# Int32 weights converted inside paced transfers, one token difference for both mixes, and a second fetch of x as bf16

## The edit

Four things change. (1) In the fronts DVE computes the difference of neighbouring tokens once, for `mk`, keeps it in eight buffers (`ddf`), and `mr` reads it. (2) The int32 tiles are no longer converted on GpSimd: each is one transfer from `wi` to `wt` that converts on its way, issued by GpSimd in the fronts given by `TURNS` and after them, and, ahead of the attention, held until a named evacuation or addition is done (`pace`). (3) The bf16 copies of x for the first statistics of chunks 1 to 7 come from memory, in two transfers per chunk, instead of from ACT or GpSimd. (4) The 15 resident tiles are written to memory in front 2, not front 1.

```diff
...
 NF32 = 29
-PREP = [2 * t + h for t in list(range(15)) + list(range(29, 65)) for h in range(2)]
-CAST = range(15, 29)
 FIRST = 30
+CASTS = {"front": list(range(15, 17)) + list(range(29, 65)), "mid": list(range(17, 29))}
 STAGES = 6
...
         spread(k, a + 2 * h + 1, a + 3 * h) + [(b, [("hs", m, 1)])]
+TURNS = (0, 0, 2, 8, 6, 6, 6, 5)
...
                 ins.append((at, [("pc", i)] + prep_next(i)))
-        if m == 1:
+        if m == 2:
             ins += spread([("ps", t) for t in range(FIRST // 2)], 1, 185)
...
         ins.append((58, [("xl", "mid", 0)]))
-    if m in (4, 5):
-        ins.append((60, [("ct", CAST[m - 4])]))
+    lo = sum(TURNS[:m])
+    ins += spread([("ct", t) for t in CASTS["front"][lo:lo + TURNS[m]]], 20, 190)
     ins += [(max(after_value(dt), 113 if m == 0 else 96), [("lc", ("b", m), dt)])
...
     ins += spread(ln_norm(b, 2), 10, 20)
+    ins += spread([("ct", t) for t in CASTS["front"][sum(TURNS):]], 30, 230)
     ins += spread(qkv0(7), 60, 108)
...
     if 0 < m < 7:
-        ins += [(p, [("ct", CAST[2 * m + h])]) for h, p in ((0, 240), (1, 480))]
+        ins += [(p, [("ct", CASTS["mid"][2 * m - 2 + h])]) for h, p in ((0, 240), (1, 480))]
     if m < 7:
...
-PREPS = (4, 8, 8, 8, 11, 11, 11, 11)
 def build_order():
-    assert FIRST + sum(PREPS) == len(PREP)
     dense = []
     for m in range(8):
-        body = front(m)
-        first = FIRST + sum(PREPS[:m])
-        prep = [("pc", i) for i in range(first, first + PREPS[m])]
-        body = put(body, spread(prep, 64, 190) if m < 4 else spread(prep, 4, 190))
-        dense += body
+        dense += front(m)
     dense += m1_alone(0)
...
         self.cast_former, cf = {}, None
+        self.pace, grew = {}, None
         for i, it in enumerate(self.order):
...
                     cf = a[0]
-                    self.hold["cast", a[0]] = ("pool" if not early else "act"
-                                               if a[0][0] == "a" and a[0][1] else "dve")
+                    self.hold["cast", a[0]] = ("dma" if a[0][0] == "a" and a[0][1] else
+                                               "pool" if not early else "dve")
                     self.hold["sq", a[0]] = "pool" if merged else "act"
-                self.bump("cast_" + self.hold["cast", a[0]], ("cast",) + a)
+                if self.hold["cast", a[0]] != "dma":
+                    self.bump("cast_" + self.hold["cast", a[0]], ("cast",) + a)
+                elif a[1] % 4 == 0:
+                    self.bump(f"cast_dma{a[1] // 4}", ("cast",) + a, 16)
+                else:
+                    self.ev["cast", a[0], a[1]] = self.ev["cast", a[0], a[1] // 4 * 4]
                 self.bump("sq_" + self.hold["sq", a[0]], ("sq",) + a)
...
                 self.bump("ka_" + self.hold["ka", a[0], a[1]], ("ka", a[0], a[1]))
+                grew = ("ka", a[0], a[1])
             elif k == "fr" and a[2]:
...
                 self.bump("xadd", ("xadd", a[0], a[1]))
+                grew = ("xadd", a[0], a[1])
                 L = ("b", a[0]) if a[0] < 8 else ("d", a[0] - 8)
...
             elif k == "pc":
-                j = a[0] - FIRST
                 self.bump("pc_" + self.prep_engine(a[0]), it)
-                if j >= 0:
-                    self.bump(f"pl_pool{j % 2}", ("pl", a[0]), 16)
-                    self.bump(f"ps_pool{j % 2}", ("ps", a[0]), 16)
             elif k == "ct":
-                self.bump(f"ct{a[0] - CAST[0]}", it, 16)
+                self.bump(f"ct{a[0]}", it, 16)
+                self.pace[a[0]] = grew if i < self.first else None
             elif k == "pl":
...
-        return "pool" if i >= FIRST or i % 2 == 0 else "act"
+        return "pool" if i % 2 == 0 else "act"
...
         P.yb = [at(f"yb{b}", [128, 2, CC, 512], BF16, xo + 16384 * b) for b in range(2)]
-        P.xbf = [at(f"xbf{i}", [128, 512], BF16) for i in range(CC)]
+        P.xbfs = at("xbf", [128, CC, 512], BF16)
+        P.xbf = [P.xbfs[:, i, :] for i in range(CC)]
         P.xsq = [at(f"xsq{i}", [128, 512], BF16) for i in range(CC)]
...
                    for i, n in enumerate(("q0", "k0", "v0"))}
-        P.pst = [at(f"pstp{i}", [128, 1024], F32, z2 + 20480 + 4096 * i) for i in range(2)]
-        P.pbf = [at(f"pbfp{i}", [128, 1024], BF16, z2 + 28672 + 2048 * i) for i in range(2)]
+        P.ddf = [at(f"ddf{i}", [128, 512], BF16, z2 + 20480 + 1024 * i) for i in range(CC)]
         P.k1 = [at(f"k1_{i}", [128, T], BF16, z2 + 4096 * i) for i in range(CC)]
...
     if k == "pl":
-        t, h, before = PREP[i] // 2, PREP[i] % 2, prep_before(i)
+        t, h, before = i // 2, i % 2, prep_before(i)
         if before is not None:
...
         P.tile_seen[t] = True
-        if t in CAST:
-            e.wait_ge(*P.at("ct", t))
-        elif t < FIRST // 2:
+        if t < FIRST // 2:
             e.wait_ge(S["kept"], P.count["kept"])
         else:
-            for h in range(2):
-                e.wait_ge(*P.at("ps", PREP.index(2 * t + h)))
+            e.wait_ge(*P.at("ct", t))
     if k >= RING:
...
         e.wait_ge(*P.at("ls", P.cast_former[L], cc))

-def act_cast(e, P, L, cc):
-    if P.cast_former[L]:
-        e.wait_ge(*P.at("ls", P.cast_former[L], cc))
-    e.wait_ge(*P.at("xr", L, cc))
-    e.activation(out=P.xbf[cc], in_=P.x[residency(L)][:, cc, :], func=AF.Identity
-                 ).then_inc(P.sem("cast", L, cc), 1)
...
             e.wait_ge(*P.at("ys", F - 10))
-    i = cc % 2
-    if i in P.dd_free:
-        e.wait_ge(*P.at(*P.dd_free[i]))
-    P.dd_free[i] = (k, F, cc)
     before = P.xnf[:, cc, 0:512]
-    n = link(P, e.tensor_tensor(out=P.dd[i], in0=P.xnf[:, cc, 1:513], in1=before,
-                                op=OP.subtract))
-    e.wait_ge(P.s["dv"], n)
+    dd = P.ddf[cc] if F < 8 else P.dd[cc % 2]
+    if F >= 8:
+        if cc % 2 in P.dd_free:
+            e.wait_ge(*P.at(*P.dd_free[cc % 2]))
+        P.dd_free[cc % 2] = (k, F, cc)
+    elif k == "mk" and F:
+        e.wait_ge(*P.at("mr", F - 1, cc))
+    if F >= 8 or k == "mk":
+        n = link(P, e.tensor_tensor(out=dd, in0=P.xnf[:, cc, 1:513], in1=before,
+                                    op=OP.subtract))
+        e.wait_ge(P.s["dv"], n)
+    else:
+        e.wait_ge(*P.at("mk", F, cc))
     dst, mu = (P.xk, P.muk) if k == "mk" else (P.xr, P.mur)
-    e.scalar_tensor_tensor(out=dst[:, cc, :], in0=P.dd[i], scalar=mu[:, cc:cc + 1], in1=before,
+    e.scalar_tensor_tensor(out=dst[:, cc, :], in0=dd, scalar=mu[:, cc:cc + 1], in1=before,
                            op0=OP.mult, op1=OP.add).then_inc(P.s[k], 1)
...
             e.wait_ge(*P.at("st0", 7, n))
-        for i in (len(PREP) - 2, len(PREP) - 1):
-            e.wait_ge(*P.at("ps", i))
+        e.wait_ge(*P.at("mr", 7, 7))
     elif ht == 0 and G >= 8 and G % 4 == 0:
...
         elif k == "ct":
-            e.dma_start(out=P.d["wt"][a[0]], in_=P.d["wf"][a[0]]).then_inc(P.sem(*it), 16)
+            pool_turn(e, P, a[0])
         elif k == "lc":
...

-def pool_load(e, P, i):
-    d, t, h = P.d, PREP[i] // 2, PREP[i] % 2
-    j = i - FIRST
-    cols = slice(h * 1024, h * 1024 + 1024)
-    if t < NF32:
-        src, dst = d["wf"][t, :, cols], P.pst[j % 2]
-    else:
-        src, dst = d["wi"][t - NF32, :, cols], P.pst[j % 2].bitcast(I32)
-    e.dma_start(out=dst, in_=src).then_inc(P.s[f"pl_pool{j % 2}"], 16)
 def pool_prep(e, P, i):
-    if i < FIRST:
-        e.wait_ge(*P.at("pl", i))
-        e.tensor_copy(out=stay_half(P, i), in_=P.raw[prep_slot(i)]).then_inc(P.s["pc_pool"], 1)
-        return
-    j = i - FIRST
-    if j == 0:
-        pool_load(e, P, i)
-        pool_load(e, P, i + 1)
-    t, h = PREP[i] // 2, PREP[i] % 2
-    src = P.pst[j % 2] if t < NF32 else P.pst[j % 2].bitcast(I32)
     e.wait_ge(*P.at("pl", i))
-    if j >= 2:
-        e.wait_ge(*P.at("ps", i - 2))
-    e.tensor_copy(out=P.pbf[j % 2], in_=src).then_inc(P.s["pc_pool"], 1)
-    e.wait_ge(*P.at("pc", i))
-    if i + 2 < len(PREP):
-        pool_load(e, P, i + 2)
-    e.dma_start(out=P.d["wt"][t, :, h * 1024:h * 1024 + 1024], in_=P.pbf[j % 2]
-                ).then_inc(P.s[f"ps_pool{j % 2}"], 16)
+    e.tensor_copy(out=stay_half(P, i), in_=P.raw[prep_slot(i)]).then_inc(P.s["pc_pool"], 1)

+def pool_turn(e, P, t):
+    if P.pace[t]:
+        e.wait_ge(*P.at(*P.pace[t]))
+    src = P.d["wf"][t] if t < NF32 else P.d["wi"][t - NF32]
+    e.dma_start(out=P.d["wt"][t], in_=src).then_inc(P.sem("ct", t), 16)

+def pool_fetch(e, P, L, cc):
+    for i in range(cc, cc + 4):
+        e.wait_ge(*P.at("ls", P.cast_former[L], i))
+    e.dma_start(out=P.xbfs[:, cc:cc + 4, :], in_=P.d["x_in"][L[1]][:, 512 * cc:512 * cc + 2048]
+                .rearrange("p (k f) -> p k f", f=512)).then_inc(P.sem("cast", L, cc), 16)
...
     src = P.x[residency(L)][:, cc, :]
+    if P.hold["cast", L] == "dma" and cc % 4 == 0:
+        pool_fetch(e, P, L, cc)
     if P.hold["cast", L] != "pool" and P.hold["sq", L] != "pool":
```

(39 more changed lines are left out.)

## The computation

```python
def layernorm(x): return (x - mean(x)) / sqrt(var(x) + 1e-5)
def ffn0(x):                       # RWKV channel mix, dim 1024
    prev = shift_by_one_token(x)   # zeros for the first token
    xr = mu_r * x + (1 - mu_r) * prev
    xk = mu_k * x + (1 - mu_k) * prev
    return sigmoid(xr @ W_r.T) * (square(relu(xk @ W_k.T)) @ W_v.T)
def attn0(x):                      # left half of the channels, 16 heads of 32
    q, k, v = (x[..., :512] @ W.T for W in (Wq, Wk, Wv))
    return softmax(q @ k.T / 8) @ v @ Wo.T + bo
def attn1(x):                      # one head of 1024, causal, softmax over the query axis
    ...
def ffn1(x):                       # hidden 3072, int32 weights times 1/127
    return (silu(x @ wg.T) * (x @ wu.T)) @ wd.T

# x: (16, 2048, 1024) float32
x = x + 0.5 * ffn0(layernorm(x)); x = x + attn0(layernorm(x)); x = x + 0.5 * ffn0(layernorm(x))
x = x + 0.5 * ffn1(layernorm(x)); x = x + attn1(layernorm(x)); x = x + 0.5 * ffn1(layernorm(x))
```

## Baseline

| what | value |
| --- | --- |
| time, median of 3 runs | 4566.32 us (lowest 4561.81) |
| profiled execution | 4566.24 us, span of its slowest core 4564.6 us |
| PE / DVE / ACT / GpSimd busy over the span | 91% / 46% / 43% / 15% |
| 120 to 180 us: PE, DVE, ACT, GpSimd busy | 38.42, 34.19, 26.14, 24.02 us of 60, clock 0.74, DMA share 0.91 |
| 300 to 360 us: the same | 52.33, 35.33, 29.97, 0.00 us of 60, clock 0.89, DMA share 0.41 |
| 700 to 800 us: the same | 88.98, 50.18, 84.37, 46.73 us of 100, clock 1.00, DMA share 0.76 |
| `wt<-wf` transfers (float32 in, bf16 out) | 14, median 6.7 us from issue to landing |
| `pstp<-wi` loads of half a tile | 72, median 6.1 us |

### Its profile

The page is one execution under the profiler, slowest core; times in us unless marked ns, Lnnn a source line. Parts: engine busy times, 40 slices in busy tenths (PEclk is TensorE's granted clock), DMA queues, the critical chain, the costliest instruction groups (busy, mean ns, idle before and its releaser), DMA issues.

```text
span 4564.6 us, 72298 instructions; the slowest of 8 cores (4546.8 to 4564.6 us)
## 1 busy us (share of the span) xinstructions
PE 4137.4 (91%) x22788; PEld 1675.6 (37%) x22788; DVE 2121.2 (46%) x3435; ACT 1985.3 (43%) x3392; POOL 664.3 (15%) x813
## 2 busy tenths in 40 slices
PE   4688778688989999899998999999999999999999
PEld 1233223223323333233333444443444444444444
DVE  6666775635254453635545455232343411243332
ACT  3354678467877667676663121243111113311110
POOL 3410455211211112112121000001000000000000
PEclk9788799899999999999999999999999999999999
DMA  8953767233343534435343546412444541134443
GB/s 250 268 175 116 222 204 247 80 114 109 112 156 114 170 123 141 141 123 178 114 153 121 177 152 201 158 38 88 146 159 161 185 166 56 75 125 166 171 149 133
DMA packets 177357, 677.52 MB, mean 148 GB/s; under 512 B 20339, under 2 KB 36867, under 8 KB 166532
## 3 DMA queue, kind: packets, MB, share of 16 engines
q1 hardware_dynamic: 160420, 608.92, 39.5%
q0 software_dynamic: 16576, 63.97, 5.1%
HBM read 582.12 MB, written 105.38 MB: 151 GB/s over the span
## 4 chain that ended last, share of the span: by engine, by line
PE 68%; DVE 12%; issue 10%; ACT 6%; DMA 3%; DVEq 1%; SPq 0%; POOL 0%; ACTq 0%; POOLq 0%
PE pb L1239 23%; PE pb L1255 13%; PE pb L1147 8%; ACT et L1405 6%; PE pb L1270 5%; PE pb L1193 3%; DVE xtmp L1653 3%; PE pb L1286 3%; PE pb L1303 3%; PE pb L1207 2%; PE pb L1319 2%; PE pb L1092 2%; DVE dd L1680 2%; PE pb L1211 1%; PE pb L1164 1%
## 5 line engine op out<-in xcount | busy, mean ns | idle before, releaser
L1239 PE MATMUL pb<-xn,ring 128*128 128x512 bf16 x6048 | 1385.7, 383 | 82.5 <-DVE t L1791 40.9
L1405 ACT ACTIVATE et<-pb,negc 128x512 bf16<-128x512 f32 x2048 | 1240.0, 689 | 461.8 <-PE pb L1193 458.7
L1239 PEld LDWEIGHTS pb<-xn,ring 128*128 128x128 bf16 x6048 | 574.1, 98 | 849.3 <-issue 211.9
L1255 PE MATMUL pb<-h,ring 128*128 128x512 bf16 x3072 | 684.4, 379 | 10.8 <-DVE h L1808 10.8
L1419 ACT ACTIVATE t<-pb 128x512 f32<-128x512 f32 x384 | 229.9, 600 | 1064.4 <-PE pb L1239 979.9
L1945 POOL CAST xbf<-x 128x512 bf16<-128x512 f32 x296 | 196.2, 666 | 2844.3 <-DVE x L1863 1405.7
L1791 DVE SCALAR_TENSOR_TENSOR t<-t,pb 128x512 f32<-128x512 f32 x384 | 262.9, 685 | 619.9 <-ACT t L1419 619.4
L1255 PEld LDWEIGHTS pb<-h,ring 128*128 128x128 bf16 x3072 | 292.6, 98 | 391.2 <-issue 52.4
L1808 DVE TENSOR_TENSOR h<-t,pb 128x512 bf16<-128x512 f32 x384 | 263.6, 686 | 204.1 <-PE pb L1239 197.4
L1815 DVE SCALAR_TENSOR_TENSOR x<-pb,x 128x512 f32<-128x512 f32 x128 | 87.8, 688 | 476.4 <-PE pb L1255 476.4
L1455 ACT ACTIVATE xsq<-x 128x512 bf16<-128x512 f32 x200 | 121.0, 626 | 349.3 <-DVE x L1728 189.1
(11 more groups left out here) (119 smaller groups left out, 3783.3 us busy)
## 6 DMA issues: line engine op xcount, KB each, us to landing
ring<-wt SPq DMA_DIRECT2D x796, 512.0 KB, 3.7
x<-x SPq DMA_DIRECT2D x24, 2048.0 KB, 9.8
pstp<-wi POOLq DMA_DIRECT2D x72, 512.0 KB, 6.1
wt<-pbfp POOLq DMA_DIRECT2D x72, 256.0 KB, 6.3
x<-x_in SPq DMA_DIRECT2D x16, 1024.0 KB, 7.2
x<-x SPq DMA_DIRECT2D x16, 1024.0 KB, 5.7
kb<-k0d SPq DMA_DIRECT2D x32, 512.0 KB, 5.8
vb<-v0d SPq DMA_DIRECT2D x32, 512.0 KB, 5.9
```

What stands on the lines that cost most here:

```text
L1239: o = e.matmul(bank, w[:, off + cc * 128:off + cc * 128 + 128], P.xn1[:, cc, :], start=(cc == 0), stop=(cc == 7))
L1255: o = e.matmul(bank, w[:, lo:lo + 128], P.h[ht], start=(ht == 0), stop=(ht == NHT - 1))
L1405: e.activation(out=P.et[h][st % 3], in_=P.pb[P.bank[it + (h,)][0]], func=AF.Exp, scale=0.125, bias=P.negc[s][:, col:col + 1]).then_inc(P.s ...
```

## On the chip

Change in run time: -0.77%.

The changed kernel takes 4530.2 us (before: 4566.3 us; ratio 0.9923, 95% interval 0.9906 to 0.9940): 36 us faster, where 34 were forecast. The total came out as forecast. Its terms did not: the single difference was put too high, front 1 too low, the second fetch of x could not be told from nothing, and one term that was put at zero turned out to be the largest.

A forecast was written before the change was run, and what follows sets the result against it. No single engine was taken to bound the dense fronts, but a chain of waits through PE, DVE, ACT and transfers. Gains of 14 + 5 + 7 + 8 = 34 us off 4566 gave 4532 us, between 4490 and 4574.

The forecast's parts named there:

- the single difference: DVE making the token difference once per front saves 14 us in the dense fronts, 8 us in fronts 5 to 7.
- the clock: Whole kernel: the granted clock may take part of the gain back; no size given.
- GpSimd's 72 conversions also go, yet nobody on the chain waits for them: Removing GpSimd's int32 conversions gains nothing by itself; only their leaving front 1 was counted, within its 7 us.
- single wait of 7.6 us: Fronts 5 to 7: one piece of the difference's 25 us on the chain, a reason to count only a third, 8 us.
- The casts of x taken from ACT: Dense fronts: ACT loses 40 casts, 24.7 us busy, few of them on the chain; 5 us gained.
- Front 1's transfers: Stores and first conversions leave front 1, where an x store took 10.8 us and an x load 8.9; 7 us gained.
- I put nothing down: The added second reads of x (14 MB, 14 transfers) and memory-to-memory int32 transfers start early enough to cost 0 us.
- the prediction's way to be slower: Converting transfers slow beside x traffic; first statistics of seven fronts wait some 6 us each; gain lost, 4600 us.

## Afterwards

### Why the prediction came out right in total and wrong in its parts

**The main cause.** Of the 44 us that the median core gains up to the end of front 7 (36 us on the slowest), 29 come from GpSimd no longer converting the int32 tiles: two kernels that differed only in this (both with the second fetch of x, the moved stores and the difference made twice) reached that point at 797.5 us with the conversions on GpSimd and at 768.8 us with converting transfers. The single difference adds 12 us to that (756.5), and the second fetch with the moved stores made the first 3 us (797.5 against 800.5 in the kernel before). In another order the parts would share differently, as two of them meet in front 0: there 13 of the 29 us are won, and PE waited up to 21.4 us for the first fetch of x, which stood behind the conversions in GpSimd's queue, and 7.1 us without them, a wait that the kernel before, without the fetch, did not have. Without the fetch the conversions cost front 0 about as much: it took 137.0 us in the kernel before and 125.9 with ACT casting x and nothing converted there (granted clock 0.80 and 0.81). How that comes about was not tried.

The other large part lies in fronts 5 to 7, 23 us in all. DVE's instructions there, each taken over the median length of its kind, were 46 us too long before and 18 after, and PE's wait for the mixed tokens fell from 17.0 us to nothing. That GpSimd's work does this was shown by itself: with converting transfers and 72 idle casts on GpSimd beside them, 15.6 us of the 29 came back, 9 of them in fronts 5 to 7, where PE's wait for the mix rose from 2.9 to 12.0 us; one multiply-add of 0.75 us took 10.2 us. The remaining 7 of the 23 us go with the clock: PE is busy 264.1 us before and 257.4 after, at a granted clock of 0.95 and 0.99. The prediction had expected the clock, if anything, to take something back.

**"GpSimd's 72 conversions also go, yet nobody on the chain waits for them": the step that failed.** It is true of semaphores and false of the engines. No instruction waited for a cast by name, but DVE, which is on the chain, was held by GpSimd's work. The signs stood in the profile before: the subtraction took 890 ns on average in fronts 5 to 7 and 510 ns in the dense fronts, against 0.41 us for a single one; and the "single wait of 7.6 us" that the prediction took for a wait was a subtraction lasting 7.57 us beside nine instructions on GpSimd without a pause:

```profile
498.12 7.57 DVE L1680 TENSOR_TENSOR dd<-xnf 128x512 bf16<-128x512 bf16 x1
```

The Trainium skill, page "SBUF — State Buffer", section "Terms", calls the ports that DVE and GpSimd share exclusive, "held for the full instruction", with the loser fully blocked. The traces here agree that DVE is held whole, but not on the length: DVE stayed held past the end of GpSimd's instruction, through those that followed without a gap (10.20 us against about 1.05 us for one of GpSimd's), and here the measurement decides. The Trainium skill, page "GPSIMD Engine Reference", section "8. Key points", names DVE instructions with two SBUF inputs among those that contend; the held multiply-add and subtraction both have two.

**The single difference was put at 14 us in the dense fronts and 8 us later, 22 in all.** The mechanism was right and the size too large: with the difference made twice the kernel was 12 us later behind front 7, 7 us of it up to front 5 and 5 us after (10 in all on the four cores whose granted clock did not differ), and its lowest time was 4538.0 us against 4529.0. The chain's share of the subtraction holds the long instances named above, so part of what the chain booked on that line was GpSimd's doing. And in the dense fronts DVE waits for PE anyway in part of the time it wins: its wait for the products of PE rose from 72 to 105 us in the first 480.

**The casts of x taken from ACT were put at 5 us.** With the casts put back on ACT and GpSimd the kernel took 4528.2 and 4535.4 us against 4529.0 to 4530.7: neither 5 us nor nothing is excluded. The fetch has a price that the forecast left out: front 1 begins 4 us later with it, as PE waits 7.1 us for the first fetch, and the load of x lands in a median 10.5 us with the fetch beside it and in 7.2 before, so that ACT's squares wait 67 us for it in the first 480. Where GpSimd still converted, the fetch with the moved stores made front 1 start 5.5 us later, and fronts 5 to 7 ran 9 us faster (308.0 against 317.0), where the fetch takes 16 casts from GpSimd and PE's wait for the mix fell from 17.0 to 2.9 us. So the conversions were not alone in holding DVE: GpSimd's casts of x did it with them.

**Front 1's transfers were put at 7 us.** The place was right: front 1 takes 13 us less (77.9 against 90.8), and the start of front 2 comes 20 us earlier. The two transfers on the chain shrank by only 2.7 us in sum (19.7 to 17.0). What cost the time was that the stores and the conversions stood there together: with only the stores in front 1 it took 80.1 us, against 77.9 with neither; with only the conversions 82.6, against 80.2 with neither (the difference made twice in these two); and with both 90.8, in the kernel before, which had no fetch. The DMA share shows the same: 0.89 with both, 0.40 with the stores alone, 0.41 with the conversions alone, 0.23 with neither. With the conversions gone the stores count for nothing: put back into front 1 they cost 2 us at front 2, and the kernel's lowest time was 4522.2 us.

**"I put nothing down" for what is added.** The converting transfers land in 9.1 us and no instruction of the trace waited for one; PE waited 7.1 us once, for the first fetch of x, where the prediction's way to be slower had seven waits of 6 us (with the gain lost these would make 4608 us, and not 4600). But the cores drift apart, 30 us behind front 7 where it was 12, and so the slowest wins 8 us less than the median. Every kernel with a part of the change showed 20 us or more, the one that kept GpSimd's conversions too. Which transfers cause it was not tried, and a part may be chance: over the whole span the cores of the kernel before lay 14 to 31 us apart from execution to execution, those of the changed kernel 27 to 36.

**Why the total was right nevertheless.** Against 22 us for the difference stand 12; against 12 for the fetch and front 1's transfers stand 3 with the conversions still there; and against nothing for the conversions, beyond their part in front 1, stand 29. That makes 44 where 34 were summed, and the drift of the cores took 8 us off in the traced executions. The range held the time by that, not by the sum: it was luck.

### What to carry to other kernels

An engine that nobody waits for can still hold one that everybody waits for. When GpSimd works beside DVE, look at the longest DVE instructions of a line, not at its median: a 0.75 us instruction that takes 6 us is a wait that none of DVE's own rows of waits shows. Where GpSimd's work falls matters as much as its amount: 29 idle casts held apart cost 2 us over the first four fronts, 30 among GpSimd's other work cost 9 us in the last three.

And a share of the chain is what a line was charged, not what it costs: before halving it, ask what one undisturbed instance takes. Two things that fill the same stretch have no price of their own: the stores or the conversions alone cost 2 us in front 1, both together about 10 (in the kernel before, without the fetch).

### What the runs showed of the hardware that was not expected

- A DVE instruction can be held across nine instructions of GpSimd and the issue of a transfer between them: 10.20 us in place of 0.75, ending 0.6 us after GpSimd's last. In the kernel before, 23 of the 24 longest ended as GpSimd paused, and one did not (615.04 us). While GpSimd worked through the run that held DVE for 10.20 us, four DVE instructions just before got through in 1.3 us each. What decides is open.
- The issue of a transfer by GpSimd (0.54 us, at 617.90 us) inside that run did not let DVE through; in the kernel before pauses of 0.56 us did.
- 72 casts of 128x1024 int32 on GpSimd that nobody reads lengthened DVE's instructions by 12 us in fronts 5 to 7 (34 against 22 us over their median lengths) and the step by 9 us.
- An int32 tile of 1 MB converted to bf16 from memory to memory landed in a median 9.1 us, and a load of 1 MB of x beside the other traffic in 10.5.
